# Recurrent AdaLN block on one core: where the second pass multiplies by wo, and when its sum leaves PSUM

**Profiler page.** One profiled execution on the slowest core, in us unless ns is written; L12 is line 12 of the kernel. 1 busy time (PEld: TensorE's weight loads), 2 busy tenths in 40 slices (PEclk: granted clock), 3 DMA queues, 4 the chain that ended last, 5 costly groups with the idle time before them and its releaser, 6 DMA issues.

```text
span 562.4 us, 13419 instructions
## 1 busy us (share of the span) xinstructions
PE 545.1 (97%) x4616; PEld 534.4 (95%) x4616; DVE 383.2 (68%) x908; ACT 341.6 (61%) x862; POOL 342.7 (61%) x475
## 2 busy tenths in 40 slices
PE   6999999999989999999999999999999999999994
PEld 3899999999989999999999999999999999999983
DVE  6999878885757655555766666676666677565763
ACT  3777777775556555565665655666665557567551
POOL 4767777660466444354766666677666677668354
PEclk9999999999999999999999999999999999999998
DMA  8666444434343222222133333333333333333254
GB/s 278 174 190 207 131 149 151 140 99 150 92 127 113 68 71 76 71 66 76 62 103 101 103 100 94 118 110 117 95 94 95 94 115 116 90 99 91 63 116 152
DMA packets 58514, 64.10 MB, mean 114 GB/s; under 512 B 5408, under 2 KB 49736, under 8 KB 58448
## 3 DMA queue, kind: packets, MB, share of 16 engines
q1 hardware_dynamic: 58448, 63.26, 37.3%
HBM read 46.44 MB, written 16.81 MB: 112 GB/s over the span
## 4 chain that ended last, share of the span: by engine, by line
PE 84%; issue 4%; POOL 4%; ACT 2%; DMA 1%; DVE 1%; SPq 1%; POOLq 0%; DVEq 0%; ACTq 0%
PE psI L1553 13%; PE psOF L1553 13%; PE psG L1553 13%; PE psWR L1611 7%; PE psWR L1512 7%; PE psWR L1423 4%; PE psWR L1458 4%; PE psOF L1458 4%; PE psOF L1423 3%; PE psOF L1539 3%; PE psC L1539 3%; PE psT L1590 2%; PE psC L1475 1%; DMA tA<-rows_d 1%; PE psT L1475 1%
## 5 line engine op out<-in xcount | busy, mean ns | idle before, releaser
L649 POOL TENSOR_TENSOR hin<-hin,uvec 128x256 f32<-128x256 f32 x64 | 50.6, 813 | 30.9 <-ACT hin L811 30.2
L656 POOL TENSOR_TENSOR hsl<-hs,hsh 128x512 fp32r<-128x512 f32 x24 | 30.9, 1288 | 52.1 <-DVE state L1268 31.6
L884 ACT ACTIVATE psOF<-psOF,biasT 128x256 f32<-128x256 f32 x64 | 26.0, 444 | 55.7 <-PE psOF L1553 55.7
L1252 DVE SCALAR_TENSOR_TENSOR lo<-psT,cb1T,hi 128x256 fp32r<-128x256 f32 x60 | 26.3, 479 | 46.5 <-ACT hi L876 46.5
L1140 DVE TENSOR_TENSOR pre<-psWR,state 128x256 f32<-128x256 f32 x44 | 18.6, 423 | 47.6 <-PE psWR L1512 47.6
L1512 PE MATMUL psWR<-hs,AT 128*128 128x128 f32 x368 | 49.7, 275 | 1.0 <-ACT hs L838 1.0
L663 POOL TENSOR_TENSOR xin<-xin,tA 128x512 f32<-128x512 f32 x32 | 41.5, 1296 | 14.1 <-DMA tA<-rows_d 14.1
L690 POOL TENSOR_TENSOR zn<-zn,tA 128x512 f32<-128x512 f32 x32 | 41.3, 1292 | 12.0 <-ACT zn L849 12.0
L1094 DVE SCALAR_TENSOR_TENSOR hin<-xin,mvA,uvec 128x256 f32<-128x256 f32 x56 | 41.2, 775 | 9.6 <-DMA h_park<-hin 9.1
L849 ACT ACTIVATE zn<-state,nmA,rstdA 128x256 f32<-128x256 f32 x64 | 35.0, 594 | 20.6 <-POOL nmA L680 20.6
L1512 PEld LDWEIGHTS psWR<-hs,AT 128*128 128x128 f32 x368 | 45.3, 191 | 1.4 <-ACT hs L838 1.2
(11 more groups left out here) (381 smaller groups left out, 2307.9 us busy)
## 6 DMA issues: line engine op xcount, KB each, us to landing
h_park<-hin SPq DMA_DIRECT2D x32, 256.0 KB, 2.2
hin<-h_park SPq DMA_DIRECT2D x64, 128.0 KB
xin<-in_L_attn_x_dram SPq DMA_DIRECT2D x64, 128.0 KB
tA<-rows_d SPq DMA_DIRECT2D x32, 256.0 KB, 4.6
out_dram<-state SPq DMA_DIRECT2D x64, 128.0 KB
xin<-in_L_attn_x_dram SPq DMA_DIRECT2D x28, 256.0 KB, 2.9
tW<-rows_d SPq DMA_DIRECT2D x32, 128.0 KB, 3.9
tG<-rows_d SPq DMA_DIRECT2D x24, 128.0 KB, 4.3
```

The lines of the kernel that those rows point to most:

```text
L649: pool.tensor_tensor(h, h, sa, ALU.add).then_inc(a_h, 1)
L884: act.activation(dst[:, m * POS:(m + 1) * POS], src[:, m * POS:(m + 1) * POS], fn, bias=biasT[:, i, m, n % NB:n % NB + 1]).then_inc(done, 1)
```

**Old kernel.**

- median of 3 executions: 564.66 us (564.34 to 566.45)
- the profiled execution: 564.33 us, span 562.4 us
- TensorE busy (PE): 545.1 us, 97% of the span
- VectorE (DVE): 383.2 us, 68%
- GpSimd (POOL): 342.7 us, 61%
- ScalarE (ACT): 341.6 us, 61%
- granted TensorE clock: 0.997 of full speed
- chain of waits that ended last: 84% of it on PE

**Task.**

```python
h = layernorm(x) * (1 + ca) + sa
# first block: h_t = tanh(h_{t-1} @ A.T + h_in @ B.T), y = h_t @ C.T, 1024 steps
x = x + ga * (layernorm(y + h_in) * gamma + beta)
h = layernorm(x) * (1 + cb) + sb
# second block: recurrent over the 8 batch elements, 1024 positions side by side... per position t:
f = sigmoid(h @ wf.T + c @ uf.T + bf)
i = sigmoid(h @ wi.T + c @ ui.T + bi)
g = tanh(h @ wc.T + c @ uc.T + bc)
c = f * c + i * g
# all rows, with the last c:
x = x + gb * tanh(h @ wo.T + c_final @ uo.T + bo)
```

**Patch.** In units with steps the product with wo moves from before the products with `c` to the unit's end. In units without steps it moves ahead of the transposes of the next tile's tokens. In units with steps (and in the unit after them) VectorE takes the sum out of psW one unit later, right behind the new state `cst`; in the units without steps it does so at the end, as before.

```diff
--- before.py
+++ after.py
@@ -1187,6 +1187,12 @@
                     prev = c0[:, :].rearrange("p (m o) -> p m o", o=1).broadcast_to([P, H, POS])
                 dve.tensor_tensor(gf[:, :, :], psF[:, :].rearrange("p (m n) -> p m n", m=H), prev, ALU.mult).then_inc(s_fc, 1)
 
+            def summed_x(n):
+
+                dve.wait_ge(s_W, n + 1)
+                dve.wait_ge(s_tW[n % 2], 16 * (n // 2 + 1))
+                dve.tensor_tensor(two(sum_of(n)), two(psW[:, :]), both(tW[:, n % 2, :]), ALU.add).then_inc(s_wx, 1)
+
             def scaled_rows(m):
                 dve.wait_ge(s_zg, m + 1)
                 dve.tensor_tensor(tiles_of(m), two(zn[:, :]), two(xin[:, m % 2, :]), ALU.add).then_inc(s_x1, 1)
@@ -1216,6 +1222,8 @@
                     else:
                         dve.wait_ge(s_chi, n_chi(n - 2))
                     dve.tensor_tensor(cst[:, :, :], i2, gf[:, :, :], ALU.add).then_inc(s_c, 1)
+                    if u <= PAIRS:
+                        summed_x(n - 1)
                 if has(m, 1, NU - 1) and m % NB:
                     mean_var(m)
                 if u == ML:
@@ -1271,11 +1279,9 @@
                 if has(n, 0, NU):
                     if n > 0:
                         kept_part(n)
-                    if n < HELD:
-                        dve.wait_ge(s_W, n + 1)
-                        dve.wait_ge(s_tW[n % 2], 16 * (n // 2 + 1))
-                        dve.tensor_tensor(two(sum_of(n)), two(psW[:, :]), both(tW[:, n % 2, :]), ALU.add).then_inc(s_wx, 1)
-                    elif n < NU - 1:
+                    if n < HELD and not rec:
+                        summed_x(n)
+                    elif HELD <= n < NU - 1:
                         if n == HELD:
                             dve.wait_ge(s_z, len(CSEQ))
                         elif n == HELD + 1:
@@ -1682,14 +1688,14 @@
                 if u == XL - 1:
                     tokens(0)
                     shift_columns()
+                if x and not rec and n < HELD:
+                    times_wo(n)
                 if has(n, 0, NU - 1):
                     tokens(n + 1)
                 if x:
                     gate_x(n, 1)
                 if has(n, NB, NU - NB) and n % NB == 0:
                     times_uo(n // NB - 1)
-                if x and n < HELD:
-                    times_wo(n)
                 if n == NU - 1:
                     pe.wait_ge(s_pre, n_pre(L))
                     pe.wait_ge(s_tW[n % 2], 16 * (n // 2 + 1))
@@ -1705,6 +1711,8 @@
                         for m in range(H):
                             gate_c(n, 1, m)
                             gate_c(n, 2, m)
+                if x and rec:
+                    times_wo(n)
 
             def add_u(o):
                 for j in range(2):
```

**Estimate beforehand.** The prediction took TensorE to set the pace of the second pass (busy 53.00 of 53 us); with the same matmuls and vector operations reordered and no new wait, the terms summed to zero: 564.4 us, range 562.0 to 566.0.

**Effect.** About level: a run takes 0.35% less time than it did.

| | before | changed |
|---|---|---|
| median of the executions | 565.56 us (564.34 to 566.45, 6 runs) | 563.39 us (562.41 to 563.96, 6 runs) |
| profiled execution | 564.33 us, span 562.4 us | 562.41 us, span 560.5 us |
| TensorE busy | 545.1 us | 542.3 us |
| VectorE busy | 383.2 us | 391.0 us |

The ratio of the changed kernel to the kernel before is 0.9965, with a 95% interval of 0.9951 to 0.9980: a small gain of 0.35%, some 2 us. The forecast was 564.4 us with a range of 562.0 to 566.0.

The account below looks back on a forecast made before the run.

Parts of the forecast that it names:

- a sum of zero: Second pass: no matmul or vector operation added or removed, only order exchanged, so zero unless a new wait arises.
- the order may flip the pace: Hand-over from wo to products with c, 19 units: 0.14 us gained per unit, 2.7 us, 562.0; over 0.5% chance 0.15.
- no new wait arises: Second pass, TensorE: the reordered matmuls bring no new wait, so the change is worth zero.
- The step about clo: In the unit shown, the sum put ahead (0.68 us) makes clo ready at 342.16, leaving 1.6 us before its matmul.
- the rival that the prediction feared for 19 units: VectorE's later clo or step makes TensorE wait in 19 units, 0.2 us each, 3.8 us: 568.4 us; chance 0.08.

**Why the forecast held, and what it left out.**

The forecast was no change, 564.4 us, from a sum of zero: the same matmuls in another order on an engine without idle time. (From the 564.66 us measured before the change a sum of zero gives 564.7; the 0.3 us taken off have no term.) The measured time was 563.39 us, a ratio of 0.9965 (0.9951 to 0.9980). It lies within half a per cent and in the range, but it is a real gain, and the sum of zero hides two terms of opposite sign, one known and set aside, the other not seen. That the outcome stayed within half a per cent was in part luck: with the second term taken away, the ratio was 0.9949 (0.9935 to 0.9962), just past half a per cent.

**The main cause is the pace of the matmuls with c, 113.3 ns apart instead of 117.8 ns.** With wo just ahead of them, the 36 products with c took 3 x 1.41 us; with wo at the unit's end they take 3 x 1.36 us, and the unit 13.19 us instead of 13.35. Seventeen units at 0.16 us and one shorter one with 0.22 us, less 0.07 us lost in the first, give the 2.87 us seen between the starts of tiles 1 and 22. With the sum moved alone the products stayed at 1.41 us and the ratio at 1.0004; with TensorE's order changed in the units with steps alone (and the later sum that it needs) the kernel took 562.32 us against 565.19 us, ratio 0.9949.

**The step "the order may flip the pace" was right in kind and was weighed wrongly.** The prediction saw both paces (1.36 and 1.41 us for the same twelve matmuls) and the turn between wo and the products with c, and worked out 19 x 0.14 = 2.7 us from them. But it gave this a chance of 0.15 for over half a per cent and left it out of the likeliest case. The pace came out as in this term in all 19 units; only in the first did a wait outweigh it. Both paces had stood in the profile of before: in each of those units wo was fast and the groups with c behind it slow, which spoke for a value other than zero.

**What turns the pace was narrowed by experiments.** Each matmul of this kernel has a weight load ahead of it, which brings in its stationary operand; the other, moving operand has 256 columns in these products. With wo behind the first 12 of the products with c, those 12 were fast and the other 24 slow. With wo straight behind the transposes it was slow itself and the gate products behind it fast. So it is a turn, not a slowing. With the sum moved alone on VectorE, the turn stayed. With the roles of the operands exchanged in the product with wo alone (weights stationary, tokens moving, as in the gates; the sum is another one then), the turn was gone at the old place, and the kernel took 563.27 us against 565.01 us. In the traces of the kernel before, the changed one and the four experiments with the roles kept, behind the first tile's start, the exits from a product with tokens stationary (wo or the projection) to a gate's product with weights stationary go from fast to slow in 82 of 83 cases, and from slow to fast in 155 of 168. The way into such a product from a gate's kept the pace in all 142 cases. The change of roles alone does not tell the whole: all 14 exceptions lie behind a projection into the bank psO, behind which 64 of 78 exits turned, while all 72 behind a projection into psC and all 101 behind wo turned. Eight of the 14 are in every other unit of the kernel with wo straight behind the transposes, and the other six are one in each trace, the projection that follows tile 24's unit. A wait of TensorE can turn the pace too, as the last section shows. Why psO differs, and what in the hardware makes the two paces, stays open.

The Trainium skill, "TensorE: Matmul & The Clock Gate", section "Back-to-back issue gap", says that the spacing in a stream of weight loads and matmuls is set by both. As the gap of an isolated matmul with 256 columns it gives 262 cycles, which at 2.4 GHz is an estimated 109.2 ns. The traces show 113.3 or 117.8 ns for a stream at a granted clock of 1.00, that is at 2.4 GHz; for the stream this measurement decides, and no run here shows a matmul by itself.

**The step "no new wait arises" missed one, worth 1.08 us.** The prediction looked at what the moved product was put in front of, and not at what it had stood between. In the unit of tile 24 wo had covered ScalarE's 0.6 us copy of psO, between the product with uo that fills this bank and the projection that overwrites it. Pulled ahead of the transposes, it left them next to each other; TensorE waited 0.8 us, and the unit took 10.18 us instead of 9.10. With wo left behind the product with uo in the units without steps, it took 9.10 us. The two other units with a product with uo, those of tiles 8 and 16, have steps, wo still stands between, and they took 10.89 us, as before.

**The step about clo held in all units with steps but the first.** The products with c start 1.4 us earlier and `clo` comes later, by the sum put in front of it. The prediction read one unit, far into the pass, and gave `clo`, the low part of the state, 1.6 us of slack; in that unit it had 1.78 us. In ten units the slack was only 0.8 to 1.0 us, for a reason that the last section gives, and TensorE did not wait. In the first unit with products with c the slack had been 1.32 us in the kernel before, less than the products moved, and only 0.06 us were left: the matmul that reads `clo` was held up, and its group of 12 took 1.58 us instead of 1.36. So the rival that the prediction feared for 19 units came true in one, worth some 0.2 us, an estimate from these two times.

**What to carry to other kernels.**

On a saturated TensorE the sum over a reordering is not zero by itself: compare the time of equal groups of matmuls in each place (here 1.36 and 1.41 us), and where it differs, count the groups that a new order puts on the other pace. Before moving a product, list its two old neighbours as well as its new ones: a product that stands between the filling and the overwriting of a bank pays for the copy of that bank. Read a slack in the first unit of a pass as well as in one of its middle. The two halves of this change were separable, and the half in the units with steps was the better kernel by the traces: from the start of tile 1 to that of tile 31 it took 363.5 us, the whole change 364.2 us, the kernel before 366.3 us.

**What the runs showed of the hardware that was not expected.**

**Two steady paces of one instruction stream.** Pairs of a weight load and a matmul with 256 columns go at 113.3 or 117.8 ns, each steady over dozens of matmuls, and the pace turns where a product with tokens stationary hands over to one with weights stationary. A change of bank alone does not turn it: ahead of 500 us none of 595 hand-overs from one gate's product to the next did, in seven traces, and all of them change the bank. A wait can: behind 500 us, where TensorE waited between two gates' products and their matmuls started 0.35 to 1.4 us apart, the pace turned in 10 of 14 cases, in both directions. In the units with steps the granted clock is 1.00 at both paces and no idle time is shown between the matmuls. All 14 exceptions in 251 lie behind a projection into the bank psO, so the bank may have a part; no run tests it.

**VectorE and GpSimd held each other up, and who started first won.** VectorE's busy time rose by 7.8 us though it does the same operations. The cause is `clo`, whose mean over 28 went from 676 to 1046 ns, 10.4 us in all; part of this overlaps the records of VectorE's next operations, which busy time counts once. The timeline of the changed kernel, then that of the kernel before, at the same place of the program:

```profile
389.89 1.27 POOL L685 TENSOR_TENSOR wx<-wx,tG 128x512 f32<-128x512 f32 x1
...
390.00 1.71 DVE L1241 TENSOR_TENSOR clo<-cst,chi 128x512 fp32r<-128x512 f32 x1
```

```profile
391.47 0.67 DVE L1233 TENSOR_TENSOR clo<-cst,chi 128x512 fp32r<-128x512 f32 x1
391.48 1.79 POOL L685 TENSOR_TENSOR wx<-wx,tG 128x512 f32<-128x512 f32 x1
```

Before, VectorE started 10 ns earlier and GpSimd's operation took 1.79 us; afterwards GpSimd started first and took 1.27 us, and `clo` took 1.71 us. This happened in ten units and cost nothing, since `clo` was still ready 0.8 us or more ahead of its matmul. With the sum moved alone `clo` took 1.7 us in the same ten units, and the ratio was 1.0004. The Trainium skill, "SBUF — State Buffer", section "Terms", describes the port pair that the two engines share as an exclusive lock held for the whole instruction, with the loser fully blocked. The trace agrees, `clo` ending at 391.71, 0.55 us behind the end of GpSimd's operation at 391.16, against 0.67 us for a `clo` that nothing holds up.
